# A graph-attention edge stage: the one-hot matrix by edge made on ScalarE, the matrix by node in bf16, the node-side rows in three bf16 parts

## The diff under test

The one-hot by node is written straight as bf16 (`hotTb`), one slot ahead instead of two, and serves both of its products; the fp32 matrix and its three casts go. The window's rows are split into three bf16 parts instead of two fp32r parts: ScalarE makes the first two, VectorE the two differences, and each product with the one-hot has three passes. The one-hot by edge leaves VectorE: ScalarE takes the absolute distance |rel - column| for each of the 12 chunks and then relu(1 - distance), once as bf16 and, at the end of its slot, once as fp32r. The diff without its lines of semaphores and unchanged tiles:

```diff
-        xrp = sb("xrp", [P, RING, 2, D], F32R)
-        hotT = sb("hotT", [P, RING, C * P], F32R)
+        xrp = sb("xrp", [P, RING, 3, D], BF16); xrest = sb("xrest", [P, 1, D])
+        apart = sb("apart", [P, C, P])
...
                         load_idx(k + 3, r, extra)
                     if ahead_win:
                         sp.wait_ge(hott_made, 3 * k + 3)
+                        settle()
+                        sp.wait_ge(xrest_made, k + 1)
                         settle()
                         load_window(k + 3, r, extra)
                     if b and ahead_order:
...
             def make_parts(k, r, u):
 
                 dve.wait_ge(win_in[r], 64 * (u + 1))
-                if not (isinstance(k, int) and k < 3):
-                    dve.wait_ge(z_made, 6 * (k - 2))
-                dve.tensor_copy(xrp[:, r, 0, :], xrw[:, r, :]).then_inc(xh_made, 1)
                 dve.tensor_scalar(rel[:, r, :], dstt[:, r, :], base[:, r, 0:1], None, ALU.subtract).then_inc(rel_made, 1)
                 dve.tensor_tensor(basep[:, r, :], base[:, r, :], pid[:], ALU.add).then_inc(basep_made, 1)
                 dve.wait_ge(xh_made, k + 1)
-                dve.tensor_tensor(xrp[:, r, 1, :], xrw[:, r, :], xrp[:, r, 0, :], ALU.subtract).then_inc(xrp_made, 1)
+                if not (isinstance(k, int) and k < 1):
+                    dve.wait_ge(xrp_made, k)
+                dve.tensor_tensor(xrest[:, 0, :], xrw[:, r, :], xrp[:, r, 0, :], ALU.subtract).then_inc(xrest_made, 1)
+
+            def make_low(k, r):
+                dve.wait_ge(xmid_made, k + 1)
+                dve.tensor_tensor(xrp[:, r, 2, :], xrest[:, 0, :], xrp[:, r, 1, :], ALU.subtract).then_inc(xrp_made, 1)
 
             def make_turned(k, r, g0, g1):
 
                 if g0 == 0:
                     dve.wait_ge(basep_made, k + 1)
                     if not (isinstance(k, int) and k < 3):
-                        dve.wait_ge(otb_copied, 3 * (k - 2))
+                        dve.wait_ge(me_made, k - 2)
                 for g in range(g0, g1):
-                    dve.tensor_scalar(hotT[:, r, 512 * g:512 * g + 512], dstb[:, r, 512 * g:512 * g + 512],
+                    dve.tensor_scalar(hotTb[:, r, 512 * g:512 * g + 512], dstb[:, r, 512 * g:512 * g + 512],
                                       basep[:, r, 0:1], None, ALU.is_equal).then_inc(hott_made, 1)
-
-            def make_hot(k, r):
-                dve.wait_ge(rel_made, k + 1)
-                if not (isinstance(k, int) and k < 3):
-                    dve.wait_ge(a_made, k - 2)
-                for g in range(G):
-                    dve.tensor_tensor(hot[:, r, 4 * g:4 * g + 4, :], iota[:].unsqueeze(1).to_broadcast([P, 4, P]),
-                                      rel[:, r, 4 * g:4 * g + 4].unsqueeze(2).to_broadcast([P, 4, P]), ALU.is_equal).then_inc(hot_made, 1)
 
             def order(k, r, u):
 
...
                 dve.tensor_tensor(reset[:, 1:QB], dst4[:, r, 0:QB - 1], dst4[:, r, 1:QB], ALU.subtract).then_inc(reset_made, 1)
 
             def first_hot(k0):
-                for k in range(2):
-                    make_parts(k0 + k, k, k0 // RING)
-                    make_turned(k0 + k, k, 0, G)
-                make_hot(k0, 0)
+                make_parts(k0, 0, k0 // RING)
+                make_turned(k0, 0, 0, G)
+                make_low(k0, 0)
 
             def slot(k, r, u, a, b, c, ahead=2):
                 qb = (r + 2) % RING
                 qc = (r + 1) % RING
-                far = (r + 2) % RING
+                far = (r + 1) % RING
                 bro = lambda i: ab[:, i, :].unsqueeze(2).to_broadcast([P, HEADS, HS])
                 hv = lambda x: x.rearrange("p (h f) -> p h f", f=HS)
                 mn = new[:, qc, HEADS * HS:SW]
...
                     dve.wait_ge(mn_made, k - 1)
                     dve.tensor_tensor(dd[:, 0, :], st[:, qc, HEADS * HS:SW], mn, ALU.subtract)
                     dve.tensor_tensor(dd[:, 1, :], m[:, qc, :], mn, ALU.subtract).then_inc(dd_made, 1)
-                if a and ahead > 1:
-                    make_parts(k + 2, far, u + 1 if r >= 1 else u)
+                if a and ahead > 0:
+                    make_parts(k + 1, far, u + 1 if r == 2 else u)
                 if b:
                     dve.wait_ge(rh_made, k)
                     dve.tensor_tensor(of_chunks(rrest[:]), by_group(psf), of_chunks(rh[:, :, 0, 0:HEADS]), ALU.subtract).then_inc(rest_step, 1)
...
                 if c:
                     dve.wait_ge(ab_made, k - 1)
                     dve.tensor_tensor(hv(new[:, qc, 0:HEADS * HS]), hv(st[:, qc, 0:HEADS * HS]), bro(0), ALU.mult).then_inc(new_part, 1)
-                if a and ahead > 1:
-                    make_turned(k + 2, far, 0, 2)
+                if a and ahead > 0:
+                    make_turned(k + 1, far, 0, 2)
                 if b:
 
                     dve.wait_ge(v_made, k)
...
                     dve.tensor_copy(mh[:, 1, :], mrest[:]).then_inc(split_step, 1)
                     dve.wait_ge(split_step, 3 * k)
                     dve.tensor_tensor(mh[:, 2, :], mrest[:], mh[:, 1, :], ALU.subtract).then_inc(ml_made, 1)
-                if a and ahead > 1:
-                    make_turned(k + 2, far, 2, G)
+                if a and ahead > 0:
+                    make_turned(k + 1, far, 2, G)
+                    make_low(k + 1, far)
                 if c:
                     dve.wait_ge(a_made, k - 1)
                     dve.tensor_tensor(hv(t2[:]), hv(psa[:, 0:HEADS * HS]), bro(1), ALU.mult).then_inc(t2_made, 1)
...
                     dve.wait_ge(d_made, k)
 
                     dve.tensor_scalar(dm[:], d[:], 0.0, None, ALU.min).then_inc(dm_made, 1)
-                if a and ahead > 0:
-                    make_hot(k + 1, (r + 1) % RING)
                 if a:
                     order(k, r, u)
                 if b:
...
 
         @block.scalar
         def _(act):
+            def split_high(k, r, u):
+                act.wait_ge(win_in[r], 64 * (u + 1))
+                if not (isinstance(k, int) and k < 3):
+                    act.wait_ge(z_made, 6 * (k - 2))
+                act.copy(xrp[:, r, 0, :], xrw[:, r, :]).then_inc(xh_made, 1)
+
+            def split_mid(k, r):
+                act.wait_ge(xrest_made, k + 1)
+                act.copy(xrp[:, r, 1, :], xrest[:, 0, :]).then_inc(xmid_made, 1)
+
+            def first_split(k0):
+                split_high(k0, 0, k0 // RING)
+                split_mid(k0, 0)
+
             def slot(k, r, u, a, b, c, ahead=2):
                 qb = (r + 2) % RING
 
...
                     if n == 0 and not (isinstance(k, int) and k == 0):
                         act.wait_ge(e_made, k)
                     act.activation(s[:, h, 512 * g:512 * g + 512], psz[:, n % 3, :], ACT.Relu, scale=0.8).then_inc(s_made, 1)
+                if a and ahead > 0:
+                    split_high(k + 1, (r + 1) % RING, u + 1 if r == 2 else u)
                 if a:
                     leaky(0, 0)
                 if b:
...
                 if b:
                     act.wait_ge(fmt_made, k)
                     act.copy(of_chunks(rh[:, :, 0, 0:HEADS]), by_group(psf)).then_inc(rh_made, 1)
+                if a and ahead > 0:
+                    split_mid(k + 1, (r + 1) % RING)
                 if a:
+                    act.wait_ge(rel_made, k + 1)
+                    if not (isinstance(k, int) and k == 0):
+                        act.wait_ge(hot_made, k)
+                    for c_ in range(C):
+                        last = act.activation(apart[:, c_, :], iota[:], ACT.Abs, bias=rel[:, r, c_:c_ + 1], scale=-1.0)
+                    last.then_inc(apart_made, 1)
+                    act.wait_ge(apart_made, k + 1)
                     if not (isinstance(k, int) and k < 3):
-                        act.wait_ge(me_made, k - 2)
-                    for g in range(G):
-                        act.wait_ge(hott_made, 3 * k + g + 1)
-                        act.copy(hotTb[:, r, 512 * g:512 * g + 512], hotT[:, r, 512 * g:512 * g + 512].bitcast(F32)).then_inc(otb_copied, 1)
-                    act.wait_ge(hot_made, 3 * (k + 1))
-                    act.copy(hotb[:, r, :, :], hot[:, r, :, :]).then_inc(hotb_made, 1)
+                        act.wait_ge(v_made, k - 2)
+                    act.activation(hotb[:, r, :, :], apart[:], ACT.Relu, bias=1.0, scale=-1.0).then_inc(hotb_made, 1)
                     leaky(1, 0)
                 if b:
                     act.wait_ge(dm_made, k)
...
                     leaky(2, 0)
                     leaky(2, 1)
                     act.copy(lin[:, :, :, 0:HEADS].rearrange("p j q h -> p q j h"), of_chunks(xl[:, r, :, D:XW])).then_inc(lin_kept, 1)
+                    if not (isinstance(k, int) and k < 3):
+                        act.wait_ge(a_made, k - 2)
+                    act.activation(hot[:, r, :, :], apart[:], ACT.Relu, bias=1.0, scale=-1.0).then_inc(hot_made, 1)
             act.wait_ge(consts, 4)
```

(20 more changed lines are left out.)

## What the kernel has to compute

```python
# N = 12500 nodes, 200000 edges sorted by dst, 8 heads x 32 features
x_l = (x @ Wl + bl).reshape(N, HEADS, OUT_DIM)
x_r = (x @ Wr + br).reshape(N, HEADS, OUT_DIM)
s = jax.nn.leaky_relu(x_l[src] + x_r[dst], NEG_SLOPE)
e = jnp.einsum('ehd,hd->eh', s, att)
m = jax.ops.segment_max(e, dst, num_segments=N)
p = jnp.exp(e - m[dst])
denom = jax.ops.segment_sum(p, dst, num_segments=N)
alpha = p / denom[dst]
out = jax.ops.segment_sum(alpha[:, :, None] * x_l[src], dst, num_segments=N)
...
# then a residual, layer norm and a mixture of 8 feed-forward experts
```

## Where the time went without the edit

| | before |
|---|---|
| median of 3 runs | 3560.44 us |
| the profiled execution: time / span | 3561.17 us / 3559.4 us |
| TensorE products, busy over the span | 3187.1 us (90%) |
| VectorE busy | 2571.0 us (72%) |
| ScalarE busy | 1605.7 us (45%) |
| GpSimd busy | 2044.4 us (57%) |
| edge stage, 1400 to 1500 us: TensorE / weight loads / VectorE / ScalarE / GpSimd busy | 93.92 / 72.12 / 87.85 / 50.81 / 76.31 us |
| granted TensorE clock in that stretch | 1.00 |

### One profiled run, no edit

One profiled execution on the slowest core, in us unless ns is written; L12 is line 12 of the kernel. 1 busy time (PEld: TensorE's weight loads), 2 busy tenths in 40 slices (PEclk: granted clock), 3 DMA queues, 4 the chain that ended last, 5 costly groups with the idle time before them and its releaser, 6 DMA issues. The chain is left out here.

```text
span 3559.4 us, 77276 instructions
## 1 busy us (share of the span) xinstructions
PE 3187.1 (90%) x21109; PEld 2277.4 (64%) x21110; DVE 2571.0 (72%) x7162; ACT 1605.7 (45%) x3039; POOL 2044.4 (57%) x2109
## 2 busy tenths in 40 slices
PE   8947999999999999999999999948999999499998
PEld 4425777777777777777777777724444444388887
DVE  7946888888888888888888888847777776122222
ACT  1113545454554555455545445416666666122222
POOL 4527777777777777777777777701222222344443
PEclk9978999999999999999999999979999999799999
DMA  9966666666666666666666666644555554466664
GB/s 285 337 206 190 184 187 186 183 186 187 183 184 188 188 182 185 190 188 185 181 190 183 183 187 190 160 99 133 190 185 174 193 173 151 120 184 179 180 178 136
DMA packets 409425, 654.12 MB, mean 184 GB/s; under 512 B 110283, under 2 KB 295540, under 8 KB 409182
## 3 DMA queue, kind: packets, MB, share of 16 engines
q1 hardware_dynamic: 307965, 357.22, 32.0%
q0 software_dynamic: 101376, 296.04, 29.6%
HBM read 499.17 MB, written 156.73 MB: 184 GB/s over the span
## 5 line engine op out<-in xcount | busy, mean ns | idle before, releaser
L384 POOL DMA_INDIRECT xl<-xl_d,idx x1584 | 1567.9, 990 | 491.6 <-issue 454.3
L553 ACT ACTIVATE s<-psz 128x512 f32<-128x512 f32 x792 | 477.8, 603 | 950.5 <-PE psz L618 511.7
L645 PE MATMUL psa<-px,hot 128*128 128x264 f32 x3168 | 807.5, 392 | 3.7 <-DVE px L535 3.7
L616 PE MATMUL psz<-hotT,xrp 128*128 128x512 f32 x1584 | 571.4, 442 | 160.7 <-DMA xl<-xl_d,idx 133.9
L645 PEld LDWEIGHTS psa<-px,hot 128*128 128x128 f32 x3168 | 564.5, 191 | 73.7 <-DVE px L535 3.8
L618 PE MATMUL psz<-ident,xl 128*128 128x128 f32 x3168 | 478.7, 274 | 0.0
L618 PEld LDWEIGHTS psz<-ident,xl 128*128 128x128 f32 x3168 | 397.3, 141 | 108.3 <-issue 1.4
L535 DVE TENSOR_TENSOR px<-xl,pse 128x1536 f32<-128x1536 f32 x264 | 449.7, 1742 | 0.3 <-ACT pse L582 0.3
L616 PEld LDWEIGHTS psz<-hotT,xrp 128*128 128x128 f32 x1584 | 240.0, 192 | 272.8 <-issue 174.3
L1571 PE MATMUL x_psy<-wd,x_hT 128*128 x1680 | 398.5, 381 | 0.2 <-issue 0.2
L1571 PEld LDWEIGHTS x_psy<-wd,x_hT 128*128 128x128 f32 x1680 | 304.0, 191 | 32.8 <-issue 0.6
(11 more groups left out here) (245 smaller groups left out, 4792.7 us busy)
## 6 DMA issues: line engine op xcount, KB each, us to landing
dstb<-dst_pad SPq DMA_DIRECT2D x132, 768.0 KB
H_d<-hrow SPq DMA_DIRECT2D x50, 1024.0 KB, 5.1
xl<-xl_d,idx POOLq DMA_INDIRECT x1584
st<-st_d SPq DMA_DIRECT2D x132, 136.0 KB
st_d<-new SPq DMA_DIRECT2D x132, 136.0 KB
xrw<-xr_d SPq DMA_DIRECT2D x132, 128.0 KB
n_st<-st_d SPq DMA_DIRECT2D x25, 544.0 KB, 6.0
x_row<-routed_d SPq DMA_DIRECT2D x105, 129.0 KB, 2.8
```

The source lines that it names most:

```text
L384: pool.indirect_dma_start(xl[:, r, j, :], None, xl_d[:, :], bass.IndirectOffsetOnAxis(idx[:, r, j:j + 1], 0)).then_inc(xl_in[r][j // 4], 16)
L553: act.activation(s[:, h, 512 * g:512 * g + 512], psz[:, n % 3, :], ACT.Relu, scale=0.8).then_inc(s_made, 1)
L616: pe.matmul(psz[:, n % 3, :], xrp[:, r, part, P * h:P * h + P], hotT[:, r, 512 * g:512 * g + 512], start=part == 0, stop=False)
L645: last = pe.matmul(psa[:, 0:HEADS * HS], hot[:, qc, j, :].bitcast(F32), px[:, qc, j, :, :].rearrange("p h f -> p (h f)"), start=j == 0, st ...
```

## Expected

TensorE was to replace GpSimd as the edge stage's bound: 14.4 + 1.4 = 15.8 us against 15.6, +0.15 us per block with some waits saved, times 132 about +18 us, giving 3578 us, range 3525 to 3635 us.

## Measured

The edit saved 0.61% of the run time.

| | before | after |
|---|---|---|
| median | 3562.09 us (4 runs, 3559.91 to 3565.91) | 3540.61 us (4 runs, 3537.82 to 3541.47) |
| span of the profiled execution | 3559.4 us | 3538.7 us |
| gathers of the edge stage, summed | 1567.9 us | 1543.8 us |
| first gather's start to the last one's end | 2050.26 us | 2026.12 us |

The ratio is 0.9939, 95% interval 0.9925 to 0.9953: 21.5 us faster. The sum of the gathers fell by 24.1 us and the stretch of time that they span by 24.1 us as well.

What follows compares the result with a forecast made beforehand.

Steps and rivals of the forecast that it cites:

- GpSimd has no slack, and VectorE's large writes stretch its gathers: Edge stage: twelve gathers, 0.99 us plus 0.31 us idle each, fill 15.6 us per block; stretched ones coincide with VectorE's large writes.
- Without the writes the gathers cost 15.0 us per block, up to 0.6 us less: Edge stage, GpSimd: unstretched, twelve gathers cost about 15.0 us, permitting up to 0.6 us less per block.
- TensorE's own work of 14.4 us per block grows by 1.4 us for the third product, to 15.8 us: Edge stage, TensorE: a third 512-column product in six steps adds 1.2 to 1.65 us per block; 14.4 + 1.4 = 15.8 us.
- TensorE, at 15.8 us, replaces GpSimd as the bound, so the kernel becomes 18 us slower: Edge stage: TensorE's 15.8 us against 15.6 is +0.15 us per block, some waits saved, times 132 about +18 us.
- ScalarE's new work falls into its idle time: Edge stage, ScalarE: net 2 to 4 us of distances and copies fits the 7.2 us per block idle before leaky steps.
- The strongest way to the other side: Edge stage: bf16 products cost 0.7 us more, TensorE near 15.2 us, gathers unstretched; 3515 us; faster by over 0.2% given 0.28.

## Review

### Why the prediction was wrong

The main cause of the outcome, 21.5 us less: the edge stage runs at the pace of GpSimd's gathers, before and after, and the change shortened them by 24.1 us in sum (1567.9 to 1543.8 us), for the most part because VectorE no longer makes the one-hot by edge from two SBUF inputs. With the kernel before unchanged but for one input of those writes, moved to PSUM, the gathers lost 26.0 us and the kernel took 3533.05 us. In the kernel after, with the writes put back beside the new work, the same move of one input took 11.4 us off the gathers and 10.3 us off the time (3547.11 to 3536.85 us).

- *GpSimd has no slack, and VectorE's large writes stretch its gathers.* Right. Of 132 gathers that started during a write of the one-hot by edge 105 were longer, by 23.6 us together; with one SBUF input none of 206 was.
- *Without the writes the gathers cost 15.0 us per block, up to 0.6 us less.* Too large: it gave all of the excess to one instruction. The one-hot by edge held 23.6 of 71.8 us; the one-hot by node held 18.6 us and stayed on VectorE (22.0 us after). Measured: 15.54 to 15.35 us per block by the gathers' starts, 0.19 us.
- *TensorE's own work of 14.4 us per block grows by 1.4 us for the third product, to 15.8 us.* This is the step that failed. Read the same way, as the block less the wait in front of its first product, TensorE's own work grew by 0.75 us, from 14.37 to 15.12 us. The third product itself was only a little over-priced: a step takes 0.21 us longer with it, about 1.3 us over six steps. What was put at nothing is the change of type: with two bf16 products TensorE's own work is 14.03 us, 0.34 us less than with two fp32r products. And the 14.4 us were not all work: about 0.25 us of it were short waits inside the block, which the added work used up.
- *TensorE, at 15.8 us, replaces GpSimd as the bound, so the kernel becomes 18 us slower.* Wrong, by that size. TensorE's own work is 15.12 us per block, just under the 15.35 us of the gathers, and so the gathers stayed the bound. The added work went into idle time: its wait per block fell from 1.15 to 0.23 us. Taking the third product away again won only 6 us (3534.73 us), while taking away one gather of twelve won 43 us (3497.81 us).
- *ScalarE's new work falls into its idle time.* Right: its idle time in front of the leaky steps fell from 880.9 to 317.0 us over the same 1,920 us, and VectorE waited for it 17.8 us in all of that (11.9 for a cast of the maxima, 3.0 for the exponentials, 2.9 for the middle part).
- *The strongest way to the other side: bf16 products make TensorE's work only 0.7 us longer, the gathers run unstretched, and the kernel takes 3515 us.* The first half is what happened, 0.75 us. The gathers kept two thirds of their excess over the median 0.946 us (47.8 of 71.8 us), hence 3540.61 us and not 3515.

What stays open: with the writes put back after the change the kernel took 3547.11 us, 16 us less than the kernel before, although VectorE makes the same writes. The excess of the gathers over their median of 0.946 us is 59.0 us there, against 71.8 us before the change. The masking of the running maximum accounts for 10.9 us less (37 gathers started during it instead of 57, and 5 were longer instead of 48) and the writes themselves for 6.5 us less (66 gathers started 0.05 to 0.50 us into one, instead of 100); other instructions cost a little more. So the excess depends on where in VectorE's program the gathers happen to start; what sets that position was not tried. It also leaves open how the 24.1 us of this change would divide between the removed writes and shifted starts.

### What to carry to other kernels

An engine whose instructions are back to back sets the pace even when the profile counts it as 76% busy: add the issue time, and then look at the spread of one instruction's durations against its median, which is where the gain lay here. Before work is moved to another engine to relieve GpSimd, look at the operands of the VectorE instructions that lengthen GpSimd's; one input in PSUM was enough here, took the kernel to 3533.05 us, and adds no work per block to TensorE or ScalarE. And a pass added to an engine with idle time is priced against that idle time, with its own type measured, not by a share of the instruction that it stands beside.

### What the runs showed of the hardware

An indirect gather of 128 rows was lengthened in all of 100 cases in which it started 0.05 to 0.50 us into a VectorE write of 0.69 us with two SBUF inputs, and in none of 135 with one of the inputs in PSUM. It is lengthened by what is left of that instruction at its start, less 0.12 to 0.13 us: 0.25 us with 0.38 us to go, at the median. The write itself is not lengthened by the gather (676 to 728 ns). A 512-column step with three bf16 passes takes 1.08 us, with two 0.87 us, and with two fp32r passes 0.91 us, by the median distance of the steps' starts at a granted clock of 0.98 to 1.00. Twelve ScalarE instructions of 128x128 one after the other take 3.61 us, 0.30 us each, while the mean duration of one is 389 ns.
